# Two up products ahead of the gate products, rounding on ScalarE, and the first weight loaded ahead of x

### What does this kernel compute?

```python
x = x + 0.5 * ternary_ffn(layernorm(x))     # stage 0
x = x + softmax_attention(layernorm(x))     # stage 1
x = x + 0.5 * ternary_ffn(layernorm(x))     # stage 2, same weights
x = x + 0.5 * fp4_ffn(layernorm(x))         # stage 3
x = x + linear_attention(layernorm(x))      # stage 4
x = x + 0.5 * fp4_ffn(layernorm(x))         # stage 5
# ternary_ffn(y): scale = mean(|W|); W -> clip(round(W / scale), -1, 1) * scale, for up, gate and down
#                 (silu(y @ up) * (y @ gate)) @ down,   256 -> 1024 -> 256
```

### What does the change do?

Three edits. (1) TensorE starts on the up products when the first weight is ternary, and computes up 0 and up 1 ahead of gate 0 and gate 1; up and gate have semaphores of their own. (2) In ternary stages `hh` is written by ScalarE instead of VectorE, and its place in ScalarE's order is behind the Silu of the next piece. (3) The transfer of the first weight is issued ahead of that of `x` on the same queue.

```diff
+            def products(e2, w, ps):      # the loop over j, k and (xh, xl) as before
             def up(e2):
                 if e2 == 0:
                     if KINDS[n] == "ternary":
-                        pe.wait_ge(s_tern, 2)
+                        pe.wait_ge(s_tern, 1)
...
+                products(e2, w_up, bank[4 + e2 % 2]).then_inc(s["up"], 1)
+            def gate(e2):
+                if w_gate is None:
+                    return
+                if e2 == 0:
+                    pe.wait_ge(s_tern, 2)
+                products(e2, w_gate, bank[6 + e2 % 2]).then_inc(s["gated"], 1)
...
             up(0)
             up(1)
+            gate(0)
+            gate(1)
             for e2 in range(2, PAIRS):
                 down(e2 - 2)
                 up(e2)
+                gate(e2)
...
         def ff_scalar(act, n):
+            def keep_high(e2):
+                act.wait_ge(s["hid"], past(n, "hid") + e2 + 1)
+                act.activation(hh[:, 2 * e2:2 * e2 + 2, columns(n)],
+                               hid[:, e2 % 2, 0:2 * W].rearrange("p (e t) -> p e t", e=2), ACT.Copy)\
+                    .then_inc(s["hh"], 1)
...
                     act.activation(act_s[:, e2 % 2, 0:2 * W], bank[4 + e2 % 2][:, 0:2 * W], ACT.Silu,
                                    scale=coef[:, 0:1]).then_inc(s["act"], 1)
+                    if e2:
+                        keep_high(e2 - 1)
...
+            if KINDS[n] == "ternary":
+                keep_high(PAIRS - 1)
...
         def ff_vector(dve, n):
-                dve.tensor_copy(hi, h).then_inc(s["hh"], 1)
+                if KINDS[n] == "fp4":
+                    dve.tensor_copy(hi, h).then_inc(s["hh"], 1)
                 dve.wait_ge(s["hh"], past(n, "hh") + e2 + 1)
                 dve.tensor_tensor(lo, h, hi, ALU.subtract).then_inc(s["hl"], 1)
...
         def _(sp):
-            sp.dma_start(x[:, :, :], ...).then_inc(s_x, 16)
             for i, name in enumerate(("w_up", "w_gate")):
                 sp.dma_start(stage[i]..., io[name]...).then_inc(s_w[i], 16)
+                if i == 0:
+                    sp.dma_start(x[:, :, :], ...).then_inc(s_x, 16)
```

More of the change, by code:

```diff
@@ L305, in gives @@
             if kind == "ternary":
-                return ff | {"up": 2 * PAIRS, "act": PAIRS, "hid": PAIRS}
+                return ff | {"up": PAIRS, "gated": PAIRS, "act": PAIRS, "hid": PAIRS}
             return ff | {"up": PAIRS, "hid": 2 * PAIRS, "bias": 1}
@@ L516, in ff_tensor @@
             hid_per_pair = 1 if KINDS[n] == "ternary" else 2
+            def products(e2, w, ps):
+                for j in range(2):
+                    e = 2 * e2 + j
+                    for k in range(DC):
+                        for part in (xh, xl):
+                            mm = pe.matmul(ps[:, j * W:(j + 1) * W], w[:, k, e * P:(e + 1) * P],
+                                           part[:, k, columns(n)],
+                                           start=(k == 0 and part is xh), stop=(k == DC - 1 and part is xl))
+                return mm
             def up(e2):
@@ L572, in ff_scalar @@
                 if KINDS[n] == "ternary":
-                    act.wait_ge(s["up"], past(n, "up") + 2 * e2 + 1)
+                    act.wait_ge(s["up"], past(n, "up") + e2 + 1)
                     act.activation(act_s[:, e2 % 2, 0:2 * W], bank[4 + e2 % 2][:, 0:2 * W], ACT.Silu,
                                    scale=coef[:, 0:1]).then_inc(s["act"], 1)
+                    if e2:
+                        keep_high(e2 - 1)
                 else:
@@ L588, in ff_vector @@
                     dve.wait_ge(s["act"], past(n, "act") + e2 + 1)
-                    dve.wait_ge(s["up"], past(n, "up") + 2 * e2 + 2)
+                    dve.wait_ge(s["gated"], past(n, "gated") + e2 + 1)
                     h = hid[:, e2 % 2, 0:2 * W]
@@ L593, in ff_vector @@
                                              ALU.mult, ALU.mult).then_inc(s["hid"], 1)
-                    dve.wait_ge(s["hid"], past(n, "hid") + e2 + 1)
                 else:
@@ L1908, in _ @@
         def _(sp):
-            sp.dma_start(x[:, :, :], io["x"].rearrange("(t p) d -> p t d", p=P)).then_inc(s_x, 16)
             for i, name in enumerate(("w_up", "w_gate")):
@@ L1912, in _ @@
                              io[name].rearrange("(k p) e -> p k e", p=P)).then_inc(s_w[i], 16)
+                if i == 0:
+                    sp.dma_start(x[:, :, :], io["x"].rearrange("(t p) d -> p t d", p=P)).then_inc(s_x, 16)
             sp.dma_start(stage[2].rearrange("p (e d) -> p e d", e=FC),
```

### What does the profiler show before the change?

One profiled execution on the slowest core, in us unless ns is written; L12 is line 12 of the kernel. 1 busy time (PEld: TensorE's weight loads), 2 busy tenths in 40 slices (PEclk: granted clock), 3 DMA queues, 4 the chain that ended last, 5 costly groups with the idle time before them and its releaser, 6 DMA issues.

```text
span 514.0 us, 10783 instructions; the slowest of 8 cores (501.1 to 514.0 us)
## 1 busy us (share of the span) xinstructions
PE 385.4 (75%) x4126; PEld 299.5 (58%) x4126; DVE 303.8 (59%) x822; ACT 223.3 (43%) x577; POOL 167.4 (33%) x365
## 2 busy tenths in 40 slices
PE   0376875848573688867997898889888978897955
PEld 0265554636352466656776686667666756675734
DVE  2878799957643567665466557656766554223132
ACT  2421544633234143333544655565556544446232
POOL 3204014010406022554524527337255273161020
PEclk9997776768785678785887989899999897678586
DMA  7791000000000024433242143323422112103000
GB/s 227 211 257 55 0 2 0 2 0 1 0 1 1 18 68 125 123 54 89 61 101 85 18 115 104 62 71 104 109 83 66 49 43 42 50 11 73 23 1 11
DMA packets 47555, 32.32 MB, mean 63 GB/s; under 512 B 28176, under 2 KB 39952, under 8 KB 47504
## 3 DMA queue, kind: packets, MB, share of 16 engines
q1 hardware_dynamic: 46736, 29.07, 21.3%
q0 software_dynamic: 624, 2.23, 1.6%
q10 hardware_dynamic: 144, 0.33, 0.2%
HBM read 26.06 MB, written 5.57 MB: 62 GB/s over the span
## 4 chain that ended last, share of the span: by engine, by line
PE 41%; DVE 16%; ACT 8%; issue 6%; POOL 4%; DMA 2%; SPq 0%; ACTq 0%; DVEq 0%; POOLq 0%
PE bank L862 9%; DVE cod L975 5%; PE bank L913 3%; ACT arena L1242 3%; PE bank L1220 2%; PE bank L1225 2%; PE bank L891 2%; PE bank L1286 2%; PE bank L1206 2%; PE bank L1337 2%; PE bank L1293 2%; PE bank L549 2%; ACT arena L1366 2%; PE bank L536 2%; DVE arena L1267 1%
## 5 line engine op out<-in xcount | busy, mean ns | idle before, releaser
L975 DVE SCALAR_TENSOR_TENSOR cod<-bank,taps,cod 128x128 f32<-128x128 f32 x192 | 73.6, 442 | 25.6 <-ACT cod L931 25.2
L862 PE MATMUL bank<-xnT,w_mix 128*128 128x256 f32 (+1 forms) x256 | 63.4, 412 | 0.0
L862 PEld LDWEIGHTS bank<-xnT,w_mix 128*128 128x128 f32 x256 | 53.2, 236 | 7.9 <-issue 0.3
L913 PE MATMUL bank<-w_z,xnT 128*128 128x256 f32 x64 | 26.6, 558 | 26.5 <-DVE cod L975 26.5
L931 ACT ACTIVATE cod<-bank,taps 128x128 f32<-128x128 f32 (+1 forms) x64 | 24.4, 446 | 34.6 <-PE bank L862 18.1
L1033 POOL TENSOR_TENSOR hid<-softmax_space 128x384 f32<-128x384 f32 x16 | 18.2, 1138 | 51.0 <-DVE softmax_space L983 42.1
L913 PEld LDWEIGHTS bank<-w_z,xnT 128*128 128x128 f32 x64 | 15.2, 261 | 30.6 <-issue 28.6
L1119 POOL TENSOR_TENSOR tern<-tern,arena 64x14 f32<-64x14 f32 (+6 forms) x112 | 29.3, 261 | 8.8
L1116 POOL TENSOR_TENSOR arena<-tern 64x14 f32<-64x14 f32 (+6 forms) x112 | 28.7, 256 | 7.7
L1425 POOL TENSOR_TENSOR softmax_space<-softmax_space,power 128x2 f32<-128x2 f32 x16 | 11.1, 696 | 60.3 <-DVE softmax_space L1409 60.2
L1267 DVE COPY arena<-bank 32x128 f32<-32x128 f32 (+1 forms) x48 | 16.1, 336 | 22.6 <-PE bank L1206 21.4
(11 more groups left out here) (243 smaller groups left out, 1017.4 us busy)
## 6 DMA issues: line engine op xcount, KB each, us to landing
w_mix<-in_w_mix SPq DMA_DIRECT2D x16, 512.0 KB, 4.2
w_z<-in_w_z SPq DMA_DIRECT2D x16, 256.0 KB, 2.7
w_out<-in_w_out SPq DMA_DIRECT2D x16, 256.0 KB, 3.1
systems<-arena SPq DMA_DIRECT2D x16, 256.0 KB, 4.5
arena<-in_w_up SPq DMA_DIRECT2D x1, 1024.0 KB, 9.5
arena<-in_w_gate SPq DMA_DIRECT2D x1, 1024.0 KB, 12.2
arena<-in_w_down SPq DMA_DIRECT2D x1, 1024.0 KB, 16.7
arena<-in_up POOLq DMA_DIRECT2D x1, 1024.0 KB, 15.3
```

The costliest lines, as they stand in the source:

```text
L862: mm = pe.matmul(bank[pair][:, j * T + first:(j + 1) * T], w_mix[u % 2][:, k, c * P:(c + 1) * P], xnT[:, k, first:T], start=(k == 0), stop ...
L913: mm = pe.matmul(bank[1][:, 0:256], xnT[:, k, OWN * P:(OWN + 1) * P], w_z[u % 2][:, k, :], start=(k == 0), stop=(k == DC - 1))
L975: dve.scalar_tensor_tensor(cv[:, dst], bank[c // 2][:, src], taps[:, u, c, TAPS - 1 - shift:TAPS - shift], cv[:, dst], ALU.mult, ALU.add). ...
```

### What were the times without the change?

| | us |
|---|---|
| median of three runs | 517.0 (512.94 to 517.41) |
| the profiled execution, device time | 515.78 |
| its span on the slowest core (core 1) | 514.0 |
| spans of the eight cores | 501.1 to 514.0 |
| PE busy | 385.4 (75%) |
| DVE busy | 303.8 (59%) |
| ACT busy | 223.3 (43%) |
| POOL busy | 167.4 (33%) |

### Faster or slower?

Run time went up by 2.5%.

The changed kernel took 529.6 us (median of 4 runs, 525.4 to 532.0) against 517.2 us (4 runs, 512.94 to 517.67): a ratio of 1.0251, 95% interval 1.0186 to 1.0315. It is slower by some 12 us. The profiled execution took 525.4 us, its slowest core, core 7, 523.6 us; the cores lie between 517.7 and 523.6 us.

What follows compares the result with a forecast made beforehand. The prediction took x through the layer norm to bound the start, and TensorE to pace stage 0's pieces. It summed 3 + 2.7 - 1 = 4.7 us, less about 1 us for the median, to 520.5 us, range 516 to 526.

Steps and rivals of the forecast that it cites:

- the microsecond taken off: Whole kernel: about 1 us subtracted from the summed loss because the median before lies in the upper part of its runs.
- The later x: Start of the kernel: x lands behind the first weight, at about 10 us; its whole delay is lost, 3 us (2 to 3.6).
- The loop through ScalarE: Stage 0: rounding behind the next piece's Silu closes a 4.0 us loop against 2.62 us, for two pieces; 2.7 us lost.
- The early start: Start of stage 0: up products begun after one ternary weight buy nothing, since the first Silu waits for the scale; zero.
- its way to 526 us: Stages 0 and 2: TensorE idles in the longer loop, its clock falls, down and up double; slower by over 1%: 0.38.
- the second step that failed: Stage 2: loop costs about 2 x 1.0 us, rounding leaving VectorE beside GpSimd gives back 2.9 us; about 1 us gained.

### Why was the prediction wrong?

The forecast was 520.5 us, no clear change; measured were 529.6 us against 517.2 us, slower by 2.5%. The main cause is not one cost but three, one for each edit. In the changed kernel's profile, against the one of before and in means of eight cores, the first use of x came 4.1 us later, stage 0 was 4.6 us longer, stage 2 1.7 us longer, and stage 3, which the forecast left out, 2.1 us longer. That is 12.5 us. The later load of x makes 4.1 us of it, the rounding on ScalarE 3.6 us (2.7 in stage 0, 0.9 in stage 2), the early and reordered products 2.7 us (1.9 and 0.8); the 2.1 us of stage 3 were not traced to one edit.

The forecast had counted 4.7 us and then taken one off, 3.7 us. The 8.8 us that it missed are 1.1 us of x, 1.9 us of stage 0, 2.7 us of stage 2 (a gain of 1 forecast, a loss of 1.7 measured), 2.1 us of stage 3, and the microsecond taken off.

**The later x: mechanism right, the size too small.** The forecast said that the layer norm of x, not the first weight, sets the start, and that a later x costs its whole delay, 3 us within 2 to 3.6. With the load of x moved alone, its statistics began at 10.1 us instead of 5.8 us and stage 0 stayed at 32.0 us: every microsecond was passed on. The delay was 4.1 to 4.3 us, since the time at which x lands before the change had been read from one core, 7.1 us; the mean of the eight was 5.8 us. That undercounts by about 1 us. The Abs of the first weight stood 4.75 us behind x in both kernels, so an earlier weight met nobody who waited for it.

**The loop through ScalarE: mechanism right, the size partly by luck.** The forecast said that the rounding of piece i behind Silu of piece i+1 closes a loop through down, up, Silu, rounding and remainder, 4.0 us for a piece against 2.62 us, 2.7 us in stage 0. The turn at full clock measured 4.01 us. With the rounding back on VectorE, stage 0 was 2.7 us shorter (36.6 to 33.9); with it still on ScalarE but behind Silu of its own piece, 2.5 us shorter (36.6 to 34.1). It is the place in the order that costs; what ScalarE as such costs, 0.2 us, is less than the cores differ. But the two turns did not cost 1.4 us each. With x loaded first and the other two edits kept, on a core whose clock stayed at 1.00, they cost 0.97 and 1.38 us, as the first of the two steps had taken 3.11 us before the change and not 2.62; two longer handovers, at the first and the last piece, brought 0.39 us that the forecast had not counted, and the sum is 2.74 us. In the mean of the cores, with x first, the rounding's edit was worth 2.2 us (35.6 - 33.4).

**The early start: the first step that failed.** The forecast said that up products started after one ternary weight buy nothing, and set them at zero. They bought nothing, but they cost. The first Silu still waits for a scale that is formed after the third weight, so TensorE finishes early and then idles 4.9 to 5.6 us before the first down product, where before the change it idled 0.8 to 2.3 us. Its granted clock fell from 1.00 to 0.50 (2.4 to 1.2 GHz), and the first down and up products ran at half speed. With the first edit alone stage 0 took 33.4 us instead of 32.0 us. With the new order of products kept, but their start put back behind the second weight, it took 32.1 us. With the first edit and the late x together, and the rounding on VectorE, it took 33.9 us, 1.9 us more than before the change. The forecast did name a falling clock, as its way to 526 us, but put it on the gaps of the loop; with x loaded first, three cores went through those gaps at 1.00. The Trainium skill (TensorE: Matmul & The Clock Gate, section "What's actually happening") says of that clock that "the default state is throttled, and activity releases the throttle"; the windows after the idle stretch, at 0.50, agree.

**Stage 2: the second step that failed, with the wrong sign.** The forecast was a gain of 1 us: 2 us lost in the loop, 2.9 us given back since VectorE would no longer round beside GpSimd's multiplication. Measured was a loss of 1.7 us. The wait beside GpSimd did not leave VectorE: the rounding had taken 3.36 us where others took 0.43, and in the changed kernel the remainder, whose two inputs are both in SBUF, took 2.14 us where others took 0.69, ending 0.54 us after GpSimd. Half of the 2.9 us, 1.45 us, was thus kept as a longer instruction. With the rounding behind Silu of its own piece the remainder met GpSimd earlier and took 2.96 us. The Trainium skill (SBUF — State Buffer, section "Who interferes with whom") lists a VectorE instruction with two SBUF inputs among those that contend with a GpSimd instruction that reads SBUF; this trace agrees, with 2.14 us against 0.69. The rounding's edit came out at 0.9 us lost in stage 2. The other 0.8 us go to the order of the products, which puts gate 0 behind up 0 and up 1: with only that order changed, the first product with gate came 9.6 us after the stage's start instead of 8.8, and stage 2 took 24.7 us instead of 23.8 us. Stage 0 does not show this, as there the first Silu waits for the scale.

**Stage 3, left out of the sum.** Its code is the same, yet it took 20.1 us instead of 18.0 us. Where it was long, TensorE's clock was low for longer: on the slowest core of the changed kernel 0.50 from 3 to 15 us into the stage, where core 1 of the kernel before had 1.00 from 10 us on. With only the product order changed it took 19.3 to 19.5 us on every core; with only x late, 19.9 to 20.0 us on four cores and 17.3 to 18.0 us on the other four; before the change, 19.3 us on two cores and 17.2 to 18.0 us on six. So it was drawn out on some or all cores by either edit alone, in one execution of each. That the shifted work meets the clock otherwise is likely but only argued; no run isolates it.

**One microsecond too many.** The forecast took 1 us off because the median of before lay high among its runs. Over 4 runs the median was 517.2 us, so there was nothing to take off.

The rounding's edit was not run by itself on the kernel before; its price is the one it has beside the early products. Left open are also about 3 us of stage 4 in the run that moved only x: it took 524.9 us in all, some 8 us above the kernel before (a ratio of 1.0156), and 4.3 us of that are x.

### What carries over to other kernels?

When work moves to another engine, write down its place in that engine's order and follow what the instruction ahead of it waits for: here a 0.6 us rounding cost 2.7 us because the Silu ahead of it waited, over two products, for the remainder that the previous rounding releases. Starting products earlier helps only if the one who reads them can start earlier too; otherwise it moves TensorE's idle time to just before the work that counts, and here, with the first edit alone, five of eight cores did that work at half clock at first. A new neighbour takes over the place of work that has moved away: ask whether it, too, is slower beside the other engine. Price a load order from all cores: before the change the first use of x lay between 4.5 and 7.4 us over the eight cores, and one core was not the mean.

### What did the runs show of the hardware?

On one queue, a load of 256 KB that was issued directly behind one of 1 MB was used 4.1 us later than when it was issued ahead of it (9.9 instead of 5.8 us, mean of eight cores). On one core it landed 9.0 us after its issue, where the large one landed 8.8 us after its own.

With the early start of the products alone, an idle stretch of TensorE of 4.0 to 5.4 us ahead of the down products went with a granted clock of 0.50 behind it, on four cores of one execution; on three cores, which idled 1.6 to 3.2 us, the clock stayed at 1.00 and the stage kept its length. A fifth core fell to 0.50 after 2.5 us, so the length of the idle stretch alone does not decide.

A subtraction of two SBUF tensors on VectorE took 2.14 us beside a GpSimd multiplication of 3.64 us, where it otherwise took 0.69 us, and 2.96 us where it met it earlier; a rounding from fp32 to fp16 took 3.36 us instead of 0.43. GpSimd took 3.64 us with each of these neighbours.
